# Causal attention on one core: a row of five key blocks taken as chunks of 384 and 256 columns

### What does this kernel compute?

```python
q, k, v = split_heads(x @ Wq), split_heads(x @ Wk), split_heads(x @ Wv)   # 16 heads of 128
q, k = _apply_rope(q, cos, sin), _apply_rope(k, cos, sin)
scores = jnp.einsum('bhqd,bhkd->bhqk', q, k) * scale
scores = jnp.where(causal[None, None], NEG_INF, scores)
attn = jax.nn.softmax(scores, axis=-1)
ctx = jnp.einsum('bhqk,bhkd->bhqd', attn, v)
```

### What does the change do?

The row of five key blocks is cut after its third block instead of after its fourth; all other rows are cut as before. The offsets of both chunks follow in the scores, the exponentials, the transposes and the evictions.

```diff
+def first_block(s, c):
+    return 3 if s % NT == 4 and c == 1 else 4 * c
+
 def chunks(s):
     h, i = divmod(s, NT)
     first = 12 * h + (i if i < 4 else 4 + 2 * (i - 4))
-    return [(first + c, c, min(CH, P * (i + 1) - CH * c)) for c in range(i // 4 + 1)]
+    return [(first + c, c, min(P * (i + 1), P * first_block(s, c + 1)) - P * first_block(s, c)) for c in range(i // 4 + 1)]
...
-                    act.activation(probs[:, s % 2, CH * c:CH * c + k], ps_s[:, score_bank(ci), 0:k], ACT.Exp,
+                    act.activation(probs[:, s % 2, P * first_block(s, c):P * first_block(s, c) + k], ps_s[:, score_bank(ci), 0:k], ACT.Exp,
...
-                act.activation(pt_hi[i // 4][:, 4 * c:4 * c + k // P, P * (i % 4):P * (i % 4) + P],
+                act.activation(pt_hi[i // 4][:, first_block(s, c):first_block(s, c) + k // P, P * (i % 4):P * (i % 4) + P],
...
-                at = (slice(4 * c, 4 * c + k // P), slice(P * (i % 4), P * (i % 4) + P))
+                at = (slice(first_block(s, c), first_block(s, c) + k // P), slice(P * (i % 4), P * (i % 4) + P))
...
+                keys = slice(P * first_block(s, c), P * first_block(s, c) + k)
...
-                                    qk_hi[:, 1, h, CH * c:CH * c + k], qk_lo[:, 1, h, CH * c:CH * c + k]):
+                                    qk_hi[:, 1, h, keys], qk_lo[:, 1, h, keys]):
...
-                    last = pe.transpose(ps_s[:, score_bank(ci), P * j:P * j + P], probs[:, s % 2, CH * c + P * j:CH * c + P * j + P], idn[:, :])
+                    last = pe.transpose(ps_s[:, score_bank(ci), P * j:P * j + P], probs[:, s % 2, P * (first_block(s, c) + j):P * (first_block(s, c) + j + 1)], idn[:, :])
```

### What does the profiler show before the change?

How to read it: one execution, slowest core, us unless ns; L and a number is a source line. 1 busy time by engine, 2 the same in 40 slices (tenths; PEclk the granted TensorE clock), 3 DMA queues, 4 the chain that set the end, 5 groups by cost and what they waited for, 6 DMA issues and landing times. The chain is left out here.

```text
span 2137.8 us, 48080 instructions
## 1 busy us (share of the span) xinstructions
PE 2040.3 (95%) x14448; PEld 1903.0 (89%) x14448; DVE 1663.1 (78%) x3908; ACT 1325.3 (62%) x3239; POOL 1099.6 (51%) x1080
## 2 busy tenths in 40 slices
PE   6849999999999999999999999999999999999868
PEld 6848999999999999999999999999999999998768
DVE  7856887777777887888777777788788877777676
ACT  6725666666666666666666666666666666666554
POOL 4436555555555555555555555555555555554143
PEclk9979999999999999999999999999999999999979
DMA  5562111111313111111312111111221111111064
GB/s 188 199 228 76 45 38 48 49 37 42 88 49 88 49 44 47 44 43 38 88 52 71 44 49 49 49 49 44 85 81 44 41 49 47 37 44 49 11 200 146
DMA packets 107682, 147.97 MB, mean 69 GB/s; under 512 B 10752, under 2 KB 71808, under 8 KB 106752
## 3 DMA queue, kind: packets, MB, share of 16 engines
q1 hardware_dynamic: 104768, 137.08, 22.7%
q10 hardware_dynamic: 2880, 10.49, 1.4%
HBM read 76.22 MB, written 20.97 MB: 45 GB/s over the span
## 5 line engine op out<-in xcount | busy, mean ns | idle before, releaser
L1031 ACT ACTIVATE probs<-ps_s,neg_max 128x512 f32<-128x512 f32 (+3 forms) x768 | 442.8, 585 | 243.7 <-DVE neg_max L1141 243.7
L1038 ACT ACTIVATE pt_hi<-ps_s 128x512 fp32r<-128x512 f32 (+3 forms) x768 | 349.2, 493 | 361.2 <-PE ps_s L1303 360.9
L1148 DVE TENSOR_TENSOR pt_lo<-ps_s,pt_hi 128x512 fp32r<-128x512 f32 (+3 forms) x768 | 403.2, 553 | 206.6 <-ACT pt_hi L1038 200.9
L963 POOL TENSOR_TENSOR qk_lo<-qk_raw,qk_hi 128x512 fp32r<-128x512 f32 x256 | 327.4, 1290 | 457.5 <-ACT qk_hi L1015 457.5
L1303 PE MATMUL ps_s<-idn,probs 128*128 128x128 f32 x2304 | 338.7, 274 | 2.5 <-ACT probs L1031 2.4
L1295 PE MATMUL ps_s<-qk_hi 128*128 128x512 f32 (+3 forms) x768 | 283.0, 368 | 1.9 <-DVE pt_lo L1148 1.0
L1314 PE MATMUL ps_c<-pt_hi,v_hi 128*128 128x512 f32 (+3 forms) x776 | 272.3, 351 | 11.5 <-DVE pt_lo L1148 11.5
L1303 PEld LDWEIGHTS ps_s<-idn,probs 128*128 128x128 f32 x2304 | 266.3, 140 | 16.9 <-ACT probs L1031 3.8
L1314 PE MATMUL ps_c<-pt_lo,v_hi 128*128 128x512 f32 (+3 forms) x776 | 268.8, 346 | 0.0
L1314 PE MATMUL ps_c<-pt_hi,v_lo 128*128 128x512 f32 (+3 forms) x776 | 268.6, 346 | 0.0
L1295 PE MATMUL ps_s<-qk_lo,qk_hi 128*128 128x512 f32 (+3 forms) x768 | 267.3, 348 | 0.0
(11 more groups left out here) (120 smaller groups left out, 5739.7 us busy)
## 6 DMA issues: line engine op xcount, KB each, us to landing
qk_raw<-rot SPq DMA_DIRECT2D x256, 128.0 KB, 2.3
qk_raw<-qk_raw SPq DMA_DIRECT2D x128, 128.0 KB, 2.2
raw_q<-in_L_attn_Wq_dram SPq DMA_DIRECT2D x34, 256.0 KB, 2.5
raw_k<-in_L_attn_Wk_dram SPq DMA_DIRECT2D x34, 256.0 KB, 2.5
raw_v<-in_L_attn_Wv_dram SPq DMA_DIRECT2D x33, 256.0 KB, 2.6
raw_o<-in_L_attn_Wo_dram SPq DMA_DIRECT2D x32, 256.0 KB, 2.7
x<-x SPq DMA_DIRECT2D x16, 512.0 KB, 3.8
ffn_x_in<-in_L_attn_x_dram ACTq DMA_DIRECT2D x10, 512.0 KB, 4.8
```

Of the source, the lines that this page charges most:

```text
L963: pool.tensor_tensor(qk_lo[:, kind, h, toks], qk_raw[:, kind, h, toks], f(qk_hi[:, kind, h, toks]), ALU.subtract).then_inc(qk_lo_done, 1)
L1031: act.activation(probs[:, s % 2, CH * c:CH * c + k], ps_s[:, score_bank(ci), 0:k], ACT.Exp, bias=neg_max[:, s % 4:s % 4 + 1], scale=-1.0 i ...
L1038: act.activation(pt_hi[i // 4][:, 4 * c:4 * c + k // P, P * (i % 4):P * (i % 4) + P], ps_s[:, score_bank(ci), 0:k].rearrange("p (j q) -> p ...
L1148: dve.tensor_tensor(pt_lo[i // 4][:, at[0], at[1]], ps_s[:, score_bank(ci), 0:k].rearrange("p (j q) -> p j q", q=P), f(pt_hi[i // 4][:, at ...
```

### How long did it take before?

| what | before |
|---|---|
| time, median of 3 | 2140.13 us |
| profiled execution: own time, span | 2139.55 us, 2137.8 us |
| TensorE busy | 2040.3 us (95%) |
| VectorE busy | 1663.1 us (78%) |
| ScalarE busy | 1325.3 us (62%) |
| matmul instructions | 14448 |
| 200 to 2000 us: TensorE waited for pt_lo ahead of context matmuls | 11.5 us, 33 times |
| 200 to 2000 us: TensorE waited for exponentials ahead of transposes | 0.9 us, once |

### Faster or slower?

About level: a run takes 0.42% less time than it did.

The changed kernel took 2131.78 us (median of 6 runs, 2129.47 to 2134.06) against 2140.92 us of the kernel before on the same chips (median of 6, 2138.3 to 2143.33): 9.1 us less, ratio 0.9958, 95% interval 0.9945 to 0.9971, so between 0.29% and 0.55% faster. Its profiled execution took 2129.47 us, with a span of 2127.7 us against 2137.8 us.

A forecast was written before the change was run, and what follows sets the result against it. The prediction took TensorE to bound the kernel where the change acts; 64 five-block rows, each going from 1.02 to 0.89 us, save about 8.5 us, so 2140.1 - 8.5 = 2131.6, say 2131.5 us, range 2127 to 2137.

The forecast's parts named there:

- That TensorE sets the time there: Between 230 and 1900 us, TensorE bounds the kernel: busy 1661.07 of 1670 us, against VectorE's 1329.94 and ScalarE's 1069.57 us.
- That 128 columns cost nearly as much as 256: In the five-block row's short chunk, three score matmuls of 128 columns take 0.33 us, three of 256 take 0.36 us.
- That 384 instead of 512 columns save 0.16 us: In the five-block row's first chunk, three score matmuls go from 0.69 us at 512 columns to 0.53 us at 384.
- The sum, 8.5 us: Score matmuls of the five-block row go from 1.02 to 0.89 us, 64 times: about 8.5 us less.
- a little would be lost in TensorE's once-a-pair wait for pt_lo: Nearly all of the 8.5 us comes through, a little lost in this wait: 2131.6, say 2131.5 us.
- The way to a slower kernel: Five-block row: 256-column masked minimum delays exponentials, transposes wait 0.3 us in 64 rows, costing 19 us; slower by over 0.2%: 0.05.

### Why was the prediction right?

The main cause of the 9.1 us is issue time on TensorE, the engine that bounds the attention stage: a score triple of 128 columns costs almost what one of 256 does, while one of 512 costs clearly more than one of 384. (A triple is the three matmuls that make the scores of one chunk.) Moving 128 columns from the long triple to the short one took 0.14 us off each of the 64 rows of five blocks, 9.2 us in all, by the starts in the traces. With the score matmuls alone cut the new way, and the other engines' chunks left, the second to the 31st pair of heads took 1730.36 us; they took 1738.60 us before and 1730.23 us with the whole change. The time of the whole kernel fell by 5.9 us with it, from 2138.82 to 2132.95 us; what is missing there lies outside those pairs.

- That TensorE sets the time there: right. It was busy for 1661 of 1670 us before and after. Making 512 instead of 384 columns of scores for the first chunk of the changed kernel, with nothing else changed, added 10.2 us to those thirty pairs (1730.23 to 1740.44 us).
- That 128 columns cost nearly as much as 256 (0.33 and 0.36 us for three): right. Making 256 columns of scores in the short chunk of the kernel before added 1.9 us to the thirty pairs, 2.0 us for 32, as that difference gives; a cost by columns would have given about 10 us. The whole kernel rose by 3.3 us, from 2138.82 to 2142.1 us. The traces have 0.45 and 0.48 us for that triple with the matmul behind it.
- That 384 instead of 512 columns save 0.16 us: right, and slightly small. The triple shown above goes from 0.78 to 0.61 us, and the one of the pair's other row of five from 0.70 to 0.53 us in the median. The first comes right behind transposes and is 0.08 to 0.09 us longer for it in both kernels; the difference hardly feels that.
- The sum, 8.5 us (64 times 0.133 us; the rounded 0.13 would give 8.3 us): measured 9.1 us, with an interval of 6 to 12 us around it. The thirty pairs went down by 8.37 us, which makes 8.9 us for 32.
- That a little would be lost in TensorE's once-a-pair wait for pt_lo, the low parts of the turned exponentials: this did not happen. That wait is 11.5 us, 33 times, in both traces. The forecast also allowed nothing for it: 2131.6 us was rounded down to 2131.5 us, which is no loss. So the number didn't suffer, but the step was wrong: the wait didn't grow as TensorE got faster.
- The way to a slower kernel, transposes that come to wait for later exponentials, did not open: TensorE waited 0.9 us for exponentials before and 1.2 us after. The masked minimum does take longer (0.36 to 0.49 us), but it isn't what holds the exponential. In the step shown it ends with its read-out at 1019.67 us (1019.53 + 0.14), and the exponential starts at 1021.24 us, behind ScalarE's own evictions:

```profile
1019.12 0.49 DVE L1146 CUSTOM_DVE_ANT_0 ps_s<-ps_s,msk,neg_part 128x256 f32<-128x256 f32 x1 [0.97 <-PE ps_s L1301]
1019.53 0.14 DVE L1146 DVE_READ_ACCUMULATOR2_ANT neg_max<- 128x1 f32 x1
1020.04 0.60 ACT L1043 ACTIVATE pt_hi<-ps_s 128x512 fp32r<-128x512 f32 x1 [0.87 <-PE ps_s L1309]
...
1020.75 0.60 ACT L1050 ACTIVATE ctx_hi<-ps_c 128x512 fp32r<-128x512 f32 x1
1021.24 0.58 ACT L1036 ACTIVATE probs<-ps_s,neg_max 128x384 f32<-128x384 f32 x1
```

The 1.57 us between them are slack. In the kernel before it was 1.75 us in the same step:

```profile
1025.15 0.14 DVE L1141 DVE_READ_ACCUMULATOR2_ANT neg_max<- 128x1 f32 x1
...
1027.04 0.68 ACT L1031 ACTIVATE probs<-ps_s,neg_max 128x512 f32<-128x512 f32 x1
```

In the pair's other row of five it is tighter, 0.79 us before and 0.69 us after in the median. Ahead of these 64 exponentials ScalarE stood idle for at most 0.12 us in either trace. That slack, more than the low busy share of VectorE, is why the lengthening cost nothing; a minimum that came 0.7 us later would have begun to hold the exponential of that other row.

That a short matmul is held up by its weight load is read from the starts in the trace (loads 0.11 us apart, one matmul only 0.06 us behind the one before it); no run changed the loads, so this part of the mechanism is read and not tested.

### What carries over to other kernels?

Price a matmul by the distance between starts, not by its own duration nor by its columns: here 0.11 us for 128 columns, 0.12 for 256, 0.18 for 384 and 0.23 for 512, each with its own weight load. Where a row has to be cut in two, cut it so that no piece falls below the width at which the stream of columns covers the weight load. Here 256 columns do and 128 don't; widths between were not tried. Evenness beyond that brought nothing. To tell effects of a few microseconds apart, measure a long repeated stretch between the same two instructions in each trace, away from the start and the end. And before a later result on a side engine is feared, read from the timeline whether it is the last thing that its consumer waits for.

### What did the runs show that was not expected?

- The first score matmul behind a run of transposes takes 0.08 us longer to the next start than one behind other products: 0.31 us (1021.99 to 1022.30) against 0.23 us (1026.35 to 1026.58) for 512 columns, and 0.26 us (1016.32 to 1016.58) against 0.17 us (1016.58 to 1016.75) for 384. The first projection matmul behind transposes has it too, in the changed kernel (0.20 us, 1019.76 to 1019.96, against 0.12 us for 256 columns). What sets it wasn't tried.
- VectorE's busy time rose by 5.2 us without more work. By the groups of instructions, the masked minima of the rows of five and six blocks go from 53.9 us (22.7 + 31.2) to 62.4 us, the plain maxima from 173.0 to 165.3 us (130.3 + 35.0), and the evictions from 419.2 to 418.9 us: 0.5 us more in all. The durations of all its instructions even sum to less, 1922.1 us against 1923.2 us. Busy time counts overlapping records once, so the records overlap less than before; the busy share of an engine can rise with no instruction added and no more work in them.
- The time outside the thirty pairs differs from kernel to kernel by 3.3 us (397.5 to 400.8 us over six traces), as much as some of these edits are worth in the whole time.
